# A fused Mamba and quantised-FFN layer on eight cores: TensorE's long tiles spread over steps, scans in halves, delta in pairs of blocks, input weights cast inside the pipeline

### What is the reference?

```python
xn = layernorm(x)                                    # x: (4, 4096, 1024)
# attn branch (selective scan), d_inner 2048, 16 states, chunks of 256 tokens that start from zero
xc, res = split(xn @ W_in.T + b_in, 2)
u = silu(causal_conv(xc, conv_w, 3 taps) + conv_b)
dlt, Bm, Cm = split(u @ W_x.T, [64, 80])
delta = softplus(dlt @ W_dt.T + b_dt)
dA = exp(delta[..., None] * -exp(A_log)); dBu = delta[..., None] * Bm * u[..., None]
h[t] = dA[t] * h[t-1] + dBu[t];  y[t] = sum_n h[t, :, n] * Cm[t, n]
attn = (y * silu(res)) @ W_out.T + b_out
# ffn branch, hidden 1024, inner 4096; weights to -1, 0, 1 times a scale, activations to 8 bits per token
q = lambda a, w: act_quant(a) @ weight_quant(w).T
ffn = q(silu(q(xn, w_gate)) * q(xn, w_up), w_down)
out = x + attn + ffn
```

### What does the change do?

- Down tiles take four steps of eight matmuls instead of two of sixteen, and output tiles two steps of eight instead of one of sixteen. The FFN takes 56 steps per chunk instead of 48, and the last step is 616 instead of 575.
- A slot's scan becomes two scans of 512 elements (two states each), the second placed later in the step; delta*B*u rotates over three PSUM banks of 512 instead of two of 1,024, and the other tiles over four banks instead of three.
- Delta is made for two channel blocks at a time, with its bias added by three more rows of the matmul. ScalarE takes three passes (Abs, Exp, Ln) and VectorE one, a step after ScalarE's, in place of two passes each in which VectorE's second stood in ScalarE's step.
- The quantised product gq is made on GpSimd instead of ScalarE.
- The first block no longer casts the input weights: 16 pieces are loaded and cast in steps -76 to -46, used from there by the first chunk's projections, and written to memory for the others.

```diff
-    FS, FL = 145, 48
+    FS, FL = 145, 56
-    RDA, RH, RHC, RD, RT = 6, 3, 5, 4, 3
+    RDA, RH, RHC, RD, RT = 6, 3, 5, 2, 2
-    psDB = [... nc.psum_tensor("psDB%d" % i, [128, 1024], F32)) for i in range(2)]
+    psDB = [... nc.psum_tensor("psDB%d" % i, [128, 512], F32)) for i in range(3)]
-    psD = [... for i in range(3)]
+    psD = [... for i in range(4)]
     def at_dt(k):
-        Q = k // 4 + 3
-        return Q if k % 4 == 0 and 0 <= Q < NQ else None
+        D = (k + 12) // 8
+        return D if k % 8 == 4 and 0 <= D < NQ // 2 else None
+    def at_wi(k):
+        return (k + 76) // 2 if k % 2 == 0 and -76 <= k < -44 else None
     def at_out(k):
-        c, s = k // 64 - 1, k % 64
-        return (c, (s - 15) // 8, (s - 15) // 4 % 2) if 0 <= c < NSC and s % 4 == 3 and 15 <= s < 31 else None
+        c, s = k // 64 - 1, k % 64 - 15
+        return (c, s // 8, s // 4 % 2, s % 4) if 0 <= c < NSC and s % 4 < 2 and 0 <= s < 16 else None
     def at_down(k):
-        d = k - FS - 40
+        d = k - FS - 41
         g, r = d // FL, d % FL
-        if not (0 <= g < NSC and r < 14 and r % 4 < 2):
-            return None
-        return g, r // 8, r // 4 % 2, r % 4
+        return (g, r // 8, r // 4 % 2, r % 4) if 0 <= g < NSC and r < 16 else None
 # first block: per eighth of the input weights
-                v.tensor_copy(wcb[r % 2][:], wcf[r % NWF][:]).then_inc(ev_wcast, 1)
-                s.dma_start(s_winT.ap()[r * 128:(r + 1) * 128, :], wcb[r % 2][:]).then_inc(wcb_out[r % 2], 16)
 # TensorE
                 if 0 <= k + 1 < NSLOT:
+                    b_product(k + 1, 0)
                 ...                      # dn, out, dt, tr, x, r
+                if 0 <= k + 1 < NSLOT:
+                    b_product(k + 1, 1)
 # ScalarE
                 if at_dt(k - 1) is not None:
-                    Q = at_dt(k - 1)
-                    e = esp[Q % 2][:]
-                    s.wait_ge(ve_ein, Q + 1)
-                    s.activation(e, e, AF.Exp, bias=0.0, scale=1.0).then_inc(ac_exp, 1)
-                    s.activation(e, e, AF.Ln, bias=csts[:, 1:2], scale=1.0).then_inc(ac_ln, 1)
+                    D = at_dt(k - 1)
+                    s.wait_ge(pe_tile, tile_no["dt", D] + 1)
+                    s.activation(esp[:], ps[:], AF.Abs, bias=0.0, scale=1.0).then_inc(ac_exp, 1)
+                    s.activation(esp[:], esp[:], AF.Exp, bias=0.0, scale=-1.0).then_inc(ac_exp, 1)
+                    s.activation(esp[:], esp[:], AF.Ln, bias=csts[:, 1:2], scale=1.0).then_inc(ac_ln, 1)
-                    s.activation(gq[i % 2][:], gu[m][:, i % 4 * 1024:(i % 4 + 1) * 1024], AF.Identity,
-                                 bias=csts[:, 3:4], scale=fst[:, 40 + m:41 + m]).then_inc(ac_gq, 1)
 # VectorE
+            def scan(k, h):
+                v.wait_ge(ac_dA, 4 * k + 2 + 2 * h)
+                v.wait_ge(pe_dbu, 2 * k + h + 1)
+                if k >= RH and h == 0:
+                    v.wait_ge(po_mul, k - RH + 1)
+                v.tensor_tensor_scan(hbuf[k % RH][:, h * 512:(h + 1) * 512], dAb[k % RDA][:, h * 512:(h + 1) * 512],
+                                     psDB[(2 * k + h) % 3][:], 0.0, ALU.mult, ALU.add).then_inc(ve_scan, 1)
                 if 0 <= k < NSLOT:
-                    v.tensor_tensor_scan(hbuf[k % RH][:], dAb[k % RDA][:], psDB[k % 2][:], 0.0, ALU.mult, ALU.add)
+                    scan(k, 0)
                 ...                      # dn, out, delta, x
+                if 0 <= k < NSLOT:
+                    scan(k, 1)
-                if at_dt(k - 1) is not None:
-                    v.wait_ge(ac_ln, Q + 1)
-                    v.scalar_tensor_tensor(delta_t[Q % RD][:], ps[:, 0:CH], bdtt[:, Q % 16:Q % 16 + 1],
-                                           esp[Q % 2][:], ALU.add, ALU.max).then_inc(free, 1)
+                if at_dt(k - 2) is not None:
+                    v.wait_ge(ac_ln, D + 1)
+                    v.scalar_tensor_tensor(delta_t[D % RD][:], ps[:], 0.0, esp[:], ALU.max, ALU.add).then_inc(free, 1)
+                if at_wi(k) is not None:
+                    v.tensor_copy(wring[q % RW][:], wif[q % 2]).then_inc(ve_wi, 1)
-                if at_dt(k) is not None:
-                    v.tensor_scalar(esp[Q % 2][:], ps[:, 0:CH], bdtt[:, Q % 16:Q % 16 + 1], 30.0, ALU.add, ALU.min)
 # GpSimd
+                if at_sec(k, 34, 8) is not None:
+                    g_.tensor_scalar(gq[i % 2][:], gu[m][:, i % 4 * 1024:(i % 4 + 1) * 1024], fst[:, 40 + m:41 + m],
+                                     M16, ALU.mult, ALU.add).then_inc(po_gq, 1)
```

More of the change, by code:

```diff
@@ L96, in build_program @@
     wdtf = salloc(p0, "wdtf", [64, DI], F32)
-    NWF = 3
-    wcf = [salloc(p0, "wcf%d" % i, [128, 4096], F32) for i in range(NWF)]
-    wcb = [salloc(p0, "wcb%d" % i, [128, 4096], BF16) for i in range(2)]
+    bdtr = salloc(p0, "bdtr", [1, DI], F32)
+    bd3 = [salloc(p0, "bd3_%d" % i, [1, DI], BF16) for i in range(3)]
     const_in = sem("const_in")
@@ L119, in _ @@
         def _(sp):
[L120 to L128, removed]
+            for dst, src in ((bint, b_in_t), (cwt, conv_w_t), (cbt, conv_b_t), (bdtr, b_dt_r),
+                             (alneg, alog_t), (hmask, hmask_in), (eye, eye_in), (bob, b_out_bc_d)):
+                sp.dma_start(dst[:], src.ap()).then_inc(const_in, 16)
+            sp.dma_start(xhalo[:], xh.ap()[0:2, :]).then_inc(halo_in, 16)
             sp.dma_start(wxf[:].rearrange("part (k c) -> part k c", k=16),
@@ L131, in _ @@
             sp.dma_start(wdtf[:], w_dtT.ap()).then_inc(wx_in, 16)
+            for i in range(3):
+                sp.wait_ge(ev_bd, (1, 3, 5)[i])
+                sp.dma_start(wdtT_bf[64 + i:65 + i, :], bd3[i][:]).then_inc(bd_in, 16)
+            sp.wait_ge(bd_in, 48)
         @block.scalar
@@ L193, in _ @@
             v.tensor_scalar(hst[:, 0:1], hst[:, 12:13], hst[:, 15:16], -1.0, ALU.mult, ALU.mult).then_inc(ev_hs, 1)
-            for r in range(1, 8):
-                cast(r)
             v.wait_ge(wx_in, 32)
             v.tensor_copy(wxT_bf[:], wxf[:])
-            v.tensor_copy(wdtT_bf[:], wdtf[:])
+            v.tensor_copy(wdtT_bf[0:64, :], wdtf[:])
         @block.tensor
@@ L241, in build_program @@
     gated = salloc(mstk, "gated", [128, RG * CH], BF16)
-    dltbf = [salloc(mstk, "dltbf%d" % i, [64, CH], BF16) for i in range(2)]
+    dltbf = [salloc(mstk, "dltbf%d" % i, [67, CH], BF16) for i in range(2)]
     crow = salloc(mstk, "crow", [128, CH], BF16)
@@ L246, in build_program @@
     Cbc = [salloc(mstk, "Cbc%d" % i, [128, 4 * CH], BF16) for i in range(RUN)]
[L247 to L250, removed]
+    esp = salloc(mstk, "esp", [128, 2 * CH], F32)
+    delta_t = [salloc(mstk, "delta_t%d" % i, [128, 2 * CH], BF16) for i in range(RD)]
+    du_t = [salloc(mstk, "du_t%d" % i, [128, 2 * CH], BF16) for i in range(2)]
+    duT = [salloc(mstk, "duT%d" % i, [128, 2 * CH], BF16) for i in range(RT)]
     dAb = [salloc(mstk, "dAb%d" % i, [128, 4 * CH], BF16) for i in range(RDA)]
@@ L259, in build_program @@
     xrel = [salloc(mstk, "xrel%d" % i, [128, 512], F32) for i in range(2)]
-    smt = [salloc(mstk, "smt%d" % i, [128, 512], F32) for i in range(2)]
+    smt = [salloc(mstk, "smt%d" % i, [128, 512], F32) for i in range(3)]
     acc = salloc(mstk, "acc", [128, 96], F32)
@@ L267, in build_program @@
     wp8 = [guT[:, 6144 + i * 1024:7168 + i * 1024] for i in range(2)]
+    wif = [gu[i][:].bitcast(F32) for i in range(2)]
     def at_dt(k):
-        Q = k // 4 + 3
-        return Q if k % 4 == 0 and 0 <= Q < NQ else None
+        D = (k + 12) // 8
+        return D if k % 8 == 4 and 0 <= D < NQ // 2 else None
     def at_tr(k):
@@ L363, in build_program, with take, hold, end @@
     assert FS + 34 > P_Q + 96 + 2 and P_A + 96 < K_WS1
-    tile_no, tile_at, uses = {}, [], [0, 0, 0]
-    held, rot = None, 0
+    tile_no, tile_at, uses = {}, [], [0, 0, 0, 0]
+    held, rot = {}, 0
+    def take(b):
+        while b in [at[0] for at in held.values()]:
+            b = (b + 1) % 4
+        uses[b] += 1
+        return b, uses[b] - 1
     def place(key):
-        b = rot if rot != held else (rot + 1) % 3
         tile_no[key] = len(tile_at)
-        tile_at.append((b, uses[b]))
-        uses[b] += 1
-        return (b + 1) % 3
+        tile_at.append(take(rot))
+        return (tile_at[-1][0] + 1) % 4
+    def hold(key):
+        held[key] = take(rot)
+        return (held[key][0] + 1) % 4
+    def end(key):
+        tile_no[key] = len(tile_at)
+        tile_at.append(held.pop(key))
     wp_no, wp_free = {}, []
@@ L383, in build_program @@
             if h == 0:
[L384 to L387, removed]
-            else:
[L389 to L397, removed]
-        if at_out(k) is not None:
-            c, f, m = at_out(k)
-            rot = place(("out", (c, f, m)))
-            for kg in range(4):
+                rot = hold(("dn", (g, f, m)))
+            wp_no["dn", (g, f, m, h)] = len(wp_free)
+            if h == 3:
+                end(("dn", (g, f, m)))
```

(82 more changed lines are left out.)

244 lines of the change are left out of this document (121 added, 123 removed).

### What did one profiled run look like?

One profiled execution on the slowest core, in us unless ns is written; L12 is line 12 of the kernel. 1 busy time (PEld: TensorE's weight loads), 2 busy tenths in 40 slices (PEclk: granted clock), 3 DMA queues, 4 the chain that ended last, 5 costly groups with the idle time before them and its releaser, 6 DMA issues.

```text
span 2893.8 us, 45526 instructions; the slowest of 8 cores (2865.6 to 2893.8 us)
## 1 busy us (share of the span) xinstructions
PE 1905.4 (66%) x11245; PEld 1126.9 (39%) x11276; DVE 1755.2 (61%) x1756; ACT 1928.0 (67%) x3690; POOL 1374.5 (47%) x836
## 2 busy tenths in 40 slices
PE   0241545565445666777769767867887877798987
PEld 0230433343223333444445444544444444454543
DVE  2322657865556454765668655874468656789790
ACT  0356889977767557855687666875368555878771
POOL 0002445756686444643456343653236434577560
PEclk9965766678657888898989989978778999899998
DMA  9678454667457764454536365334623545354726
GB/s 310 186 234 240 150 166 139 202 198 228 139 175 221 223 201 130 139 174 133 171 99 172 91 202 161 99 103 146 196 96 96 164 138 182 114 164 142 234 93 200
DMA packets 316252, 481.16 MB, mean 166 GB/s; under 512 B 19618, under 2 KB 228770, under 8 KB 313892
## 3 DMA queue, kind: packets, MB, share of 16 engines
q1 hardware_dynamic: 314852, 469.86, 53.5%
q10 hardware_dynamic: 1152, 8.39, 0.7%
HBM read 433.03 MB, written 45.15 MB: 165 GB/s over the span
## 4 chain that ended last, share of the span: by engine, by line
PE 32%; ACT 27%; issue 15%; DVE 11%; DMA 6%; POOL 4%; DVEq 1%; ACTq 1%; SPq 1%; POOLq 0%
ACT dAb L829 12%; PE psD L795 8%; PE psD L693 7%; DVE hbuf L994 6%; PE psD L737 4%; PE psD L705 3%; PE psY L805 3%; PE psDB L674 2%; PE psD L729 2%; POOL hC L1186 2%; ACT guT L974 2%; ACT L854 2%; DMA guT<-w_ffn 1%; ACT L829 1%; POOL guT L1199 1%
## 5 line engine op out<-in xcount | busy, mean ns | idle before, releaser
L1186 POOL TENSOR_TENSOR hC<-hbuf,Cbc 128x1024 bf16<-128x1024 bf16 x512 | 1085.2, 2121 | 1074.0 <-PE psY L805 685.4
L994 DVE TENSOR_TENSOR_SCAN hbuf<-dAb,psDB 128x1024 bf16<-128x1024 bf16 x512 | 1161.2, 2278 | 241.0 <-PE psDB L674 206.7
L829 ACT ACTIVATE dAb<-delta_t,alneg 128x255 bf16<-128x255 bf16 x2048 | 861.2, 494 | 2.0 <-ACT crow L904 0.4
L795 PE MATMUL psD<-wring,xqf 128*128 128x512 fp8e4 x2048 | 539.4, 411 | 107.7 <-DVE delta_t L1026 43.6
L674 PE MATMUL psDB<-diagB,duT 128*128 128x256 bf16 x2048 | 363.4, 308 | 155.6 <-DVE hbuf L994 128.2
L805 PE MATMUL psY<-hC,eye 128*128 128x256 bf16 x2048 | 360.0, 306 | 47.7 <-DVE gated L1102 47.5
L795 PEld LDWEIGHTS psD<-wring,xqf 128*128 128x128 bf16 x2048 | 205.9, 104 | 344.3 <-issue 188.2
L674 PEld LDWEIGHTS psDB<-diagB,duT 128*128 128x128 bf16 x2048 | 216.9, 109 | 225.6 <-issue 180.9
L737 PE MATMUL psD<-xnsc,wring 128*128 128x256 bf16 x1024 | 168.2, 318 | 178.3 <-DVE delta_t L1026 115.1
L805 PEld LDWEIGHTS psY<-hC,eye 128*128 128x128 bf16 x2048 | 216.7, 109 | 160.3 <-issue 80.9
L1026 DVE SCALAR_TENSOR_TENSOR delta_t<-psD,bdtt,esp 128x256 bf16<-128x256 f32 x128 | 61.0, 476 | 353.0 <-ACT esp L838 352.7
(11 more groups left out here) (118 smaller groups left out, 2055.3 us busy)
## 6 DMA issues: line engine op xcount, KB each, us to landing
wring<-s_w SPq DMA_DIRECT2D x256, 512.0 KB, 7.2
guT<-w_ffn SPq DMA_DIRECT2D x192, 512.0 KB, 4.5
wring<-s_winT SPq DMA_DIRECT2D x128, 512.0 KB, 7.7
wring<-s_woutT SPq DMA_DIRECT2D x128, 512.0 KB, 9.1
wcf<-w_inT SPq DMA_DIRECT2D x8, 2048.0 KB, 17.3
s_w<-guT SPq DMA_DIRECT2D x96, 128.0 KB, 4.6
s_winT<-wcb ACTq DMA_DIRECT2D x8, 1024.0 KB, 15.3
xt<-xh SPq DMA_DIRECT2D x16, 512.0 KB, 7.0
```

Of the source, the lines that this page charges most:

```text
L795: mm = t.matmul(ps[:], xqf[:, k2 * CH + m * 128:k2 * CH + (m + 1) * 128], w[:, k2 * 512:(k2 + 1) * 512], start=(k2 == 0), stop=(k2 == 7))
L829: s.activation(dAb[n % RDA][:, i * CH + 1:(i + 1) * CH], delta_t[Q % RD][:, 1:CH], AF.Exp, bias=0.0, scale=alneg[:, q * 16 + g * 4 + i:q * ...
L994: v.tensor_tensor_scan(hbuf[k % RH][:], dAb[k % RDA][:], psDB[k % 2][:], 0.0, ALU.mult, ALU.add).then_inc(ve_scan, 1)
L1186: g_.tensor_tensor(hC[k % RHC][:], hbuf[k % RH][:], Cbc[u % RUN][:], ALU.mult).then_inc(po_mul, 1)
```

### How fast was the old version?

| | |
|---|---|
| time, median of 3 (lowest to highest) | 2886.28 us (2880.64 to 2899.35) |
| the profiled execution's own time | 2895.34 us |
| its span on the slowest core | 2893.8 us (all cores 2865.6 to 2893.8) |
| busy: ScalarE (ACT) | 1928.0 us, 67% |
| busy: TensorE (PE) | 1905.4 us, 66%, mean granted clock 0.836 |
| busy: VectorE (DVE) | 1755.2 us, 61% |
| busy: GpSimd (POOL) | 1374.5 us, 47% |
| DMA | 481.16 MB, 166 GB/s on average |

### What was expected?

No single engine was taken to bound the kernel: each runs its list in order and waits for the others. Start, slots and end summed as 2886 - 55 - 240 + 80 = 2671 us, range 2530 to 2820.

### Did it help?

The changed kernel took 2627.13 us (2609.45 to 2653.72), the kernel before 2886.53 us. Some executions of any of these kernels run slower, with the cores of one die at a lower granted clock; the ratios, and the times and differences from here on, are taken without them, which makes the changed kernel 2617.98 us (269 us faster) and leaves the kernel before at 2886.53 us. The profiled execution's own time was 2617.98 us, its span 2616.4 us at a mean granted clock of 0.857 (0.836 before). In it TensorE is busy for 1834.1 us (70%), ScalarE for 1844.8 us (71%), VectorE for 1737.8 us (66%) and GpSimd for 1436.6 us (55%).

A forecast was written before the change was run, and what follows sets the result against it.

The forecast's parts named there:

- The wait in front of delta: VectorE's largest idle time, 352.7 us until ScalarE's logarithm is done; delta a step later and half as often takes it apart.
- 240 us back in the slots: Expected from all slot changes together, first to last scan: slots from 4.98 us to about 4.5 us each.
- removed pile-ups: On TensorE: smaller pieces and the fourth bank remove pile-ups; no size of its own, part of the 240 us.
- Pairs: Delta on VectorE: 128 times two passes of 0.476 us give way to 64 of about 0.74 us, some 75 us saved.
- ScalarE pace the slots at 4.5 us: In the slots: ScalarE, fuller than the other engines, stays close behind, so slots fall only to about 4.5 us.
- gq's 78.7 us: ScalarE loses gq, 78.7 us, to GpSimd, which has room.
- The split scans: On VectorE: 512 more scan instructions cost perhaps 36 us, an estimate.
- The bare end: After the last scan: 576 matmuls lie bare, 150 us; last evictions some 165 us after it instead of 84, 80 us lost.
- The start: Before the first scan: casting in the pipeline saves an 8 MB read-back, but other weights' preparation fills queues; 55 us saved.

### Why was the prediction right in its time and half right in its reasons?

**The main cause.** What took the kernel from 2886.53 us to some 2620 us is that TensorE and VectorE wait less for each other around the delta tile, by three parts of the change together: the later read of delta, the fourth rotating bank, and delta made for pairs of blocks. Each was taken out of the changed kernel (2617.98 us in the executions compared here). With delta for single blocks in place of pairs it took 2746.17 us (128 us back); with delta in ScalarE's step again, 2723.65 us (106 us back); with three rotating banks in place of four, 2773.96 us against 2610.10 us with four and otherwise the same kernel (164 us back). Three banks and delta in ScalarE's step together, with all the rest of the change kept but the short pieces, took 2866.90 us, 0.9941 (0.9914 to 0.9968) of the time before: all but some 20 us of the gain were gone. The waits go with it. VectorE stood 352.7 us in front of delta before and 117.3 after, TensorE 241.6 us in front of tiles whose bank delta had to free, and 66.7 after; against this, TensorE's wait for the scans to free the banks of delta*B*u grew, from 128.2 to 245.8 us. TensorE's busy time fell by 71 us too, at a mean granted clock of 0.857 in place of 0.836; what that clock is worth in the time was not separated.

**The wait in front of delta.** The prediction made the 352.7 us of VectorE its main term and expected 240 us back in the slots, by the later step, fewer passes, lighter ScalarE and removed pile-ups together; the 240 was not worked out from these parts. The slots gave 360 us, of which some 124 are work that moved behind them, by the run with the FFN's 56 steps alone (below). The wait is a cause, but not one that could be taken away by itself: with delta moved a step later in the kernel before, it fell to 99.8 us and the kernel took 3125.91 us, 238 us more than before. A delta read later holds its PSUM bank longer, and TensorE, which takes its list in order, waited 467.2 us for it and kept VectorE's scans waiting for 593.2 us behind. The step that failed is that the removal of delta's wait was counted as a gain of its own; in the old arrangement it is bought with TensorE's wait for the bank. With pairs it does gain by itself, with three banks (93 us) as with four (106 us). That the forecast time came so near is in part luck: against the forecast the slots gave 120 us more, the start 43 us less, and the end cost 14 us more, so that the errors partly cancel. The Trainium skill, "PSUM — Partial Sum Buffer", section "Engine vs sequencer instructions", says that the queues of VectorE, ScalarE and GpSimd are strictly first in, first out and that matmuls start and complete in program order; the trace agrees as far as it shows this: 37 transposes stood for 165.0 us in all until delta freed their bank, and VectorE waited 593.2 us for the scans' products, which stand in the same list.

**Pairs.** The prediction counted pairs as work saved on VectorE, some 75 us. The rows have 78.5 us (121.9 before, 43.4 after). But the run with single blocks shows another worth: VectorE's delta work differs there by 9 us, the time by 128. What pairs do in the finished kernel is to halve the number of tiles that hold a bank during a trip through two engines: TensorE stood for delta 59 times and 190.5 us with single blocks, 23 times and 66.7 us with pairs. The traces show the holding itself. Taken from the start of a delta tile's matmul to the end of VectorE's last read of it, the median tile holds its bank for 6.0 us in the kernel before, 9.2 us there with the later read, 8.1 us with single blocks in the changed kernel and 8.5 us in the changed kernel; over all tiles that is 977, 1247, 1127 and 600 us. Pairs also seem to be what lets the later step pay: with three banks and single blocks it cost 238 us, with three banks and pairs it gained 93. This is not shown by itself, since other parts of the change differ between these kernels. The other parts that were tried alone moved the time by at most 12 us; VectorE's first pass, which the change took out of the tile's trip, was not tried alone; from the kernel before with the later read to the single blocks, which differ by it among other things, the holding fell from 1247 to 1127 us, and by the pairs from 1127 to 600. Pairs alone in the kernel before were not tried.

**The fourth bank.** "Smaller pieces and the fourth bank remove pile-ups" was one phrase, without a number. The bank is the largest single part, 164 us, and the smaller pieces are worth nothing: with long pieces the changed kernel took 2610.10 us. The Trainium skill, "Perfetto Trace Analysis", section "Matmul Optimizations", asks that all eight banks be used. This kernel used eight before (four for the scans, one for the sums, three that rotate) and uses eight after (three, one, four). The kernel with three rotating banks leaves one of the eight unused and is the slower one, as the page would have it: TensorE's wait for delta is 118.7 us there and 63.1 with the fourth bank, its wait for gsb 98.9 and 22.5. A return of that bank to the scans was not tried, so what the two divisions of eight banks are worth against each other is not shown.

**ScalarE.** The prediction let ScalarE pace the slots at 4.5 us and counted gq's 78.7 us as relief. With the quantised product gq back on ScalarE, 68 us more of its time, the kernel took 2629.76 us, 12 us more than the changed one and within its spread (2609.45 to 2636.28). ScalarE had the time to spare, and the slots went to 4.27 us.

**The split scans.** Their price was estimated at 36 us and is 32.4 us of VectorE's time (1193.6 and 1161.2). Their place is worth nothing: with both halves one right behind the other the kernel took 2611.84 us.

**The bare end.** With the FFN's last group begun after the last slot, TensorE's matmuls lie bare at the end; 80 us were predicted for it and 94 measured. The mechanism was right: behind the last scan TensorE is busy for 152 of 178 us, where the forecast had 150 of 165. What the sum left out is the other side. With the FFN's 56 steps per chunk alone, in the kernel before, the slots gave back 124 us and the end cost 111, at an unchanged time of 2883.96 us. Part of the 360 us of the slots is thus only work that moved behind them, and the predicted 240 us lacked it.

**The start.** With the input weights cast inside the pipeline, 55 us were predicted and 12 came. The first block did get short: the load of x behind it starts at 25.2 us in the chain that ended last, where it started at 89.2. But the casts in the pipeline wait for their loads one after the other. In the chain that ended last, at the start of the changed kernel, loads of the input weights alternate with casts:

```profile
51.10 11.36 DMA gu<-w_inT
...
62.55 1.24 DVE wring L1137
...
63.85 9.66 DMA gu<-w_inT
...
73.61 1.24 DVE wring L1137
```

The last of these casts starts at 136.1 us, and the last matmul of the first chunk's r projections at 166.6 us, where it started at 189.8: of the 64 us 23 are left there. The chain then goes through the preparation of the output weights and of the FFN's, whose first pass on ScalarE starts at 202.1 us in place of 213.4, 11 us earlier; the first scan is 12 us earlier. The term was mis-sized because it named no time for the new loads and casts: the queues moved 182 GB/s between 40 and 80 us, where the old first block had 320.

**What stays open.** The three parts overlap: 128, 106 and 164 us are prices in the finished kernel and add up to more than the gain. Their order in another kernel is not settled by them.

### What carries over to other kernels?

Before moving a reader of a PSUM tile to a later step, count how long the tile then holds its bank and which tile of TensorE's list comes next into that bank: the move saved 253 us of VectorE's wait and cost 238 us of time with three banks and single blocks, and gained 93 us with three banks and pairs and 106 with four. When two engines wait for each other, a wait of one is no measure of what its removal brings; look at who queues behind the buffer that the move keeps busy. Work moved off the busiest engine (gq, off ScalarE) and evened-out pieces on TensorE moved the time by no more than 12 us here.

### What did the runs show of the hardware?

Between 40 and 80 us the queues moved 182 GB/s with loads of the input weights in pieces of 1,024 KB and two buffers, and 320 GB/s with the first block's loads of 2,048 KB and three; both have write-backs beside them. The DMA issues, the first of the kernel before, the others of the kernel after (issuer, count, KB each, median us from issue to landing):

```profile
wcf<-w_inT SPq DMA_DIRECT2D x8, 2048.0 KB, 17.3
...
gu<-w_inT SPq DMA_DIRECT2D x16, 1024.0 KB, 9.8
...
s_winT<-wring SPq DMA_DIRECT2D x16, 512.0 KB, 11.2
```

In this program a buffer is loaded again only when its cast is done, so a load of 9.8 us and a cast of 1.2 us alternate on two buffers. Cutting a scan of 1,024 elements in two costs 1205 x 2 - 2278 = 132 ns per slot by the means, but VectorE's busy time on scans grows by only 32.4 us over 512 slots, 63 ns each: 1,024 halves of 1205 ns would be 1233.9 us and keep it busy for 1193.6, so the records of neighbouring scans overlap in the trace. GpSimd makes gq in 1122 ns where ScalarE took 1232 ns in the kernel before.
